# Reordering the turn of a Taylor linear-attention stage on TensorE and VectorE

### What is the reference?

```python
x = x + _L0_attn_ref(_layernorm(x, axis=-1), Wq, Wk, Wv, Wo)
# inside: b=1, l=4096, N_HEADS=16, FEAT=16, HEAD_DIM=64, CHUNK=128
def taylor_exp(x):      # (b, h, l, f) -> (b, h, l, 1 + f + f*f)
    x2 = (x[..., :, None] * x[..., None, :]).reshape(*x.shape[:-1], f * f) / r2
    return jnp.concatenate([ones, x / rrd, x2 / rd], axis=-1)
def step(carry, xs):    # one chunk of 128 rows
    S, z = carry
    qi, ki, vi = xs
    attn = jnp.einsum('bhid,bhjd->bhij', qi, ki) * mask
    num = jnp.einsum('bhij,bhje->bhie', attn, vi) + jnp.einsum('bhid,bhde->bhie', qi, S)
    den = attn.sum(-1) + jnp.einsum('bhid,bhd->bhi', qi, z)
    yi = num / (den[..., None] + EPS)
    S = S + jnp.einsum('bhjd,bhje->bhde', ki, vi)
    z = z + ki.sum(2)
    return ((S, z), yi)
return y @ Wo.T         # y: 4096 x 1024, Wo.T: 1024 x 256
```

### What was edited?

The order of the turn's items changes on TensorE and ScalarE, and with it that of the ring's banks: the transpose of x goes from behind the first scores to the end of the turn and runs four chunks ahead in place of three; the second join goes from between the two transposes of keys and queries to in front of them; the second half of the values goes from between the transposes of y to behind the first half. On VectorE `rest_of_keys` goes behind the second state update, and `last_products` in front of the third. The statistics of x, eight chunks in one place of each of three turns, are taken as four there and four behind `last_products`.

```diff
     PER_TURN = (NT - SECOND) // TURNS
+    PER_GAP = PER_TURN // 2
...
-        TURN = [("sc", 1, 0), ("xT", 3, 0), ("out", 0, 0), ("p", -1, 0), ("jn", 0, 0), ("a", 1, 0), ("a", 1, 1),
-                ("sc", 1, 1), ("out", 0, 1), ("a", 1, 2), ("a", 1, 3), ("bk", 2, 0), ("jn", 0, 1), ("bq", 2, 0),
-                ("qk", 3, 0), ("v", 3, 0), ("jn", 0, 2), ("yT", 0, 0), ("v", 3, 1), ("yT", 0, 1)]
-        ORDER = [(kind, i + lag, part) for i in range(-3, NT + 1) for kind, lag, part in TURN
+        TURN = [("sc", 1, 0), ("out", 0, 0), ("p", -1, 0), ("jn", 0, 0), ("a", 1, 0), ("a", 1, 1),
+                ("sc", 1, 1), ("out", 0, 1), ("a", 1, 2), ("a", 1, 3), ("jn", 0, 1), ("bk", 2, 0), ("bq", 2, 0),
+                ("qk", 3, 0), ("v", 3, 0), ("v", 3, 1), ("jn", 0, 2), ("yT", 0, 0), ("yT", 0, 1), ("xT", 4, 0)]
+        ORDER = [(kind, i + lag, part) for i in range(-4, NT + 1) for kind, lag, part in TURN
...
                          (keep_causal, 1, (0,)), (add_state, 0, (0,)), (norm, 4, ()), (scale, 0, (1,)),
-                         (rest_of_keys, 2, ()), (add_state, 0, (1,)), (keep_causal, 1, (1,)), (rest_of_queries, 2, ()),
-                         (add_state, 0, (2,)), (last_products, 3, ()), (rest_of_y, 0, (0,)),
+                         (add_state, 0, (1,)), (rest_of_keys, 2, ()), (keep_causal, 1, (1,)), (rest_of_queries, 2, ()),
+                         (last_products, 3, ()), (add_state, 0, (2,)), (rest_of_y, 0, (0,)),
                          (rest_of_y, 0, (1,))]
...
                             if i < TURNS:
-                                statistics(dve, SECOND + i * PER_TURN, SECOND + (i + 1) * PER_TURN)
+                                t0 = SECOND + i * PER_TURN
+                                statistics(dve, t0, t0 + PER_GAP)
+                            if i == TURNS:
+                                other_inverses(dve)
+                            round_piece(dve, i - TURNS - 1)
+                        if 0 <= i < TURNS and step is last_products:
+                            t0 = SECOND + i * PER_TURN
+                            statistics(dve, t0 + PER_GAP, t0 + PER_TURN)
                             if i == TURNS - 1:
                                 dve.wait_ge(six_done, NT)
                                 other_variances(dve)
-                            if i == TURNS:
-                                other_inverses(dve)
-                            round_piece(dve, i - TURNS - 1)
```

### What did one profiled run look like?

One profiled execution on the slowest core, in us unless ns is written; L12 is line 12 of the kernel. 1 busy time (PEld: TensorE's weight loads), 2 busy tenths in 40 slices (PEclk: granted clock), 3 DMA queues, 4 the chain that ended last, 5 costly groups with the idle time before them and its releaser, 6 DMA issues. The chain is left out here.

```text
span 1673.1 us, 42293 instructions; the slowest of 8 cores (1668.2 to 1673.1 us)
## 1 busy us (share of the span) xinstructions
PE 1577.4 (94%) x17798; PEld 1175.1 (70%) x17798; DVE 1331.1 (80%) x2209; ACT 971.7 (58%) x1391; POOL 394.6 (24%) x338
## 2 busy tenths in 40 slices
PE   6999999999999999789999799997878999999987
PEld 4788888888888888689999667776753444444443
DVE  6888888888887777678887567778677999999927
ACT  5444444444444444388776565563733787778772
POOL 1000000000000000189998475644100000000001
PEclk9999999999999999999999999999986999999999
DMA  5000000000000000300000000000353333333000
GB/s 168 2 3 15 14 14 14 15 13 14 15 11 2 3 2 3 97 14 1 2 1 1 23 1 1 1 1 1 110 160 55 55 62 62 62 62 65 2 2 13
DMA packets 34284, 48.58 MB, mean 29 GB/s; under 512 B 7288, under 2 KB 25472, under 8 KB 32640
## 3 DMA queue, kind: packets, MB, share of 16 engines
q1 hardware_dynamic: 34096, 45.86, 11.9%
HBM read 32.28 MB, written 12.32 MB: 27 GB/s over the span
## 5 line engine op out<-in xcount | busy, mean ns | idle before, releaser
L2406 DVE TENSOR_REDUCE soft_pm<-soft_ring 128x1 f32<-128x1024 f32 x256 | 310.5, 1223 | 27.8 <-PE soft_ring L2470 21.8
L2392 ACT ACTIVATE x_X<-soft_ring 128x1024 f32<-128x1024 f32 x256 | 262.3, 1025 | 100.6 <-PE soft_ring L2480 97.9
L627 ACT ACTIVATE tay_qaT<-tay_ring 128x512 f32<-128x512 f32 x128 | 69.6, 597 | 178.7 <-PE tay_ring L726 178.6
L2507 PE MATMUL soft_acc<-x_X,x_V 128*32 128x256 f32 x2048 | 164.7, 394 | 1.7 <-ACT x_X L2392 0.8
L637 ACT ACTIVATE tay_pk<-tay_sc 128x1024 f32<-128x1024 f32 x64 | 65.7, 1026 | 88.8 <-PE tay_ob L113 88.5
L2480 PE MATMUL soft_ring<-soft_q,soft_k 50*128 50x512 f32 x384 | 96.0, 496 | 0.0
L877 POOL TENSOR_TENSOR tay_piece<-tay_piece,tay_inv 128x256 f32<-128x256 f32 (+1 forms) x18 | 11.0, 611 | 359.1 <-DVE tay_inv L873 359.1
L2470 PE MATMUL soft_ring<-soft_k,soft_q 48*128 48x512 f32 x384 | 89.0, 462 | 1.9 <-DVE soft_pm L2406 1.9
L2507 PEld LDWEIGHTS soft_acc<-x_X,x_V 128*32 128x32 f32 x2048 | 40.5, 108 | 67.8 <-issue 60.5
L113 PEld LDWEIGHTS tay_jn<-tay_vt,z_quant 128*64 128x64 f32 x1984 | 65.5, 137 | 22.4 <-issue 18.3
L113 PE MATMUL tay_jn<-tay_vt,z_quant 128*64 128x65 f32 x1984 | 78.2, 226 | 2.0 <-DVE tay_S L504 2.0
(11 more groups left out here) (423 smaller groups left out, 4672.2 us busy)
## 6 DMA issues: line engine op xcount, KB each, us to landing
soft_k<-k SPq DMA_DIRECT2D x72, 128.0 KB, 3.8
k<-x_parts SPq DMA_DIRECT2D x16, 512.0 KB, 3.9
x_X<-in_x SPq DMA_DIRECT2D x3, 1024.0 KB, 16.4
quantized<-tay_piece SPq DMA_DIRECT2D x18, 128.0 KB, 1.7
z_quant<-quantized SPq DMA_DIRECT2D x6, 384.0 KB, 7.4
soft_q<-q SPq DMA_DIRECT2D x72, 32.0 KB, 3.6
x_k<-k SPq DMA_DIRECT2D x18, 128.0 KB, 4.0
x_we<-in_We SPq DMA_DIRECT2D x8, 256.0 KB
```

Of the source, the lines that this page charges most:

```text
L627: act.activation(own[:, :, r * PAIR:r * PAIR + PAIR, :], ring[:, BANK["a", n, part], :].rearrange("p (j c t) -> p j c t", j=2, t=P), ACT.S ...
L2392: act.activation(pk[:, t % 2, 2 * half:2 * half + 2, :], ring[:, SLOT["sc", t, half], :, :], ACT.Exp).then_inc(exp_done, 1)
L2406: dve.tensor_reduce(pm[h % 2][:, qt, kb:kb + 1], ring[:, SLOT["max", h, qt, kb], :, :], axis=AX.XY, op=ALU.max).then_inc(max_done, 1)
L2507: last = pe.matmul(acc[h % 2][CG * j:CG * j + CG, QUERIES[part]], g.V[:, tile, h, :], pk[:, t % 2, j, QUERIES[part]], start=s == 0 and par ...
```

### What were the times without the change?

| | before |
|---|---|
| three timed runs | 1680.62, 1681.76, 1751.67 us (median 1681.76) |
| profiled execution, its own time | 1674.88 us |
| span of its slowest core | 1673.1 us (cores 1668.2 to 1673.1) |
| busy over the span | TensorE 1577.4 us (94%), VectorE 1331.1 (80%), ScalarE 971.7 (58%), GpSimd 394.6 (24%) |
| 80 to 380 us | TensorE 296.74, VectorE 250.35, ScalarE 140.55 us busy of 300, granted clock 1.00 |
| 380 to 680 us | TensorE 294.96, VectorE 231.86, ScalarE 141.18 us busy of 300, granted clock 1.00 |
| idle of TensorE, 80 to 680 us, longest entry | 5.9 us in 26 waits, ahead of the transpose of x |

### What did the forecast say?

The prediction took TensorE to bound the first 700 us, where the change is; net 0.38 us, about 0.1 and 0.1 to 0.2 sum to 0.6 us per turn, times 31, 19 us, giving 1662 us, range 1651 to 1676.

### Did it help?

Faster: a run takes 1.1% less time than it did.

The changed kernel takes 1662.32 us (median of 4 runs, 1658.24 to 1793.02), the kernel before 1681.19 us beside it (median of 4): ratio 0.989, 95% interval 0.9847 to 0.9933. The change saves 18.9 us, or 1.1%. Each median includes one disturbed run (1793.02 and 1751.67 us), which the ratio leaves out.

The account below looks back on a forecast made before the run.

Parts of the forecast that it names:

- What bounds the stage: First 700 us: TensorE bounds the stage, busy 296.7 of 300 us between 80 and 380 us; only shortening its own sequence counts.
- 0.6 us per turn, 19 us in all: Loop of the first stage: the savings on TensorE sum to 0.6 us per turn, times 31, 19 us.
- The transpose of x, called a matter of switches: Between scores and outputs on TensorE: 0.65 us goes, at most 0.27 returns behind y's transposes, net 0.38 us per turn.
- The values' second half, 0.1 to 0.2 us by its steps: On TensorE: the values' second half leaving its place between the transposes of y saves another 0.1 to 0.2 us per turn.
- The second join, about 0.1 us and refilling: On TensorE: the second join leaving its place between two transposes saves one switch, about 0.1 us, and refilling.
- VectorE's margin: VectorE, last join's state update to take_opposite: 6.8 us, ending some 0.6 us before the next first join needs it.
- the way to the slower side: Negative VectorE margin: first join waits about 1 us longer per turn, losing 0.4 us; 1694 us. Over 2% slower: chance 0.01.
- The statistics, perhaps 1 us gained: First three turns: taking the statistics of x in fours spares perhaps 1 us in all.

### Why was the prediction right in time and where its sum was not?

The prediction was 1662 us, 1651 to 1676; the kernel takes 1662.3 us. Its time and direction held, its account of the causes only in part, and that the two times agree so closely is luck: a cause was misnamed, a term was worth nothing, and of the measured 18.9 us the traces show only 15.4 in the layer that changed.

**The main cause.** About half of the gain, 0.28 to 0.29 of 0.59 us per turn, is a wait of TensorE that the new order of the ring takes away. The ring is three PSUM banks that the items of a turn take one after the other, so an item waits until the item three places ahead of it has been read. Ahead of the transpose of x that was the first half of y's transpose, which VectorE read late. In the changed kernel it is the second half of the values, which ScalarE reads early.

**What bounds the stage: right.** The prediction said that TensorE's own sequence sets the first layer's time. With the change a turn is 20.59 us in place of 21.18, and the last chunk of the layer is added to x 15.4 us earlier, while everything behind takes 974 us as against 973.

**0.6 us per turn, 19 us in all: right per turn, too high in turns.** Measured are 0.59 us per turn. The prediction multiplied by 31, but only 26 of the 31 steps between output projections get shorter by that, which makes 15.3 us, and the layer gave back 15.4. The turn in which VectorE takes the variances of the later chunks lasts 21.4 us in both kernels, and the last turns have no values or transpose of x to compute: there one set of scores waits 1.65 us for VectorE's rest of the queries, where it was 0.34 before.

**The transpose of x, called a matter of switches: the cause was misnamed.** The prediction saw 0.65 us between scores and outputs go, at most 0.27 come back, and credited the net 0.38 to moving the transpose. The steps now show 0.65 gone and 0.21 back, 0.44. But 0.28 of that is the wait, which the move by itself does not take away. VectorE read y's first half only behind the state update and `last_products`. With that one read moved ahead of `last_products` on VectorE and nothing changed on TensorE, the step from scores to outputs fell from 0.86 to 0.57 us and the kernel took 1666.4 us against 1675.0, ratio 0.9937, over half of the change's 0.989. Moving the transpose of x alone, the move that the prediction valued most, made the kernel slower, 1703.0 us, because it then waited 1.13 us for the same read. Where the wait is already gone, moving it is worth 0.16 us a turn: between scores and outputs one switch of shape stands in place of two, and behind the transposes of y, which have its own shape, it adds none. With it alone put back into the changed kernel a turn took 20.72 us in place of 20.58 (ratio to the kernel before 0.9902, which the times alone do not tell from 0.989).

**The values' second half, 0.1 to 0.2 us by its steps: wrong in size and in kind.** Its own steps are worth nothing (6.39 against 6.38 us from the first product of queries and keys to the scores). What it does is to put the values' second half, which ScalarE reads early, three places ahead of the transpose of x in the ring. With the values moved and `last_products` taken ahead of the third state update, and nothing else, the ratio was 0.9933 and the wait gone: the transpose of x started 0.50 us before VectorE began to read y's first half. The prediction never followed the ring, so it did not see that the move of the transpose needs that of the values. In the changed kernel, too, the transpose starts at 219.75 us and VectorE's read of y at 221.23; in the old ring's order it would have had to wait for that read. The errors of +0.06 us in the transpose's term, -0.1 to -0.2 in this one and +0.05 in the join's nearly cancelled.

**The second join, about 0.1 us and refilling: right.** With this move alone the turn loses 0.15 us (2.30 to 2.14 us from the last differences to the first product of queries and keys), ratio 0.9968 with an interval up to 1.0004. The three parts, 0.28 of wait, 0.16 of the transpose and 0.15 of the join, make the 0.59.

**VectorE's margin: right.** The prediction held that the chain from the last join over the state update to the next first join would still end 0.6 us early. It takes 6.8 us as reckoned and ends 0.84 us early, so the way to the slower side did not open.

**The statistics, perhaps 1 us gained: not borne out.** With this regrouping alone, in the old order, the kernel got slower, ratio 1.0035: the statistics stand in front of VectorE's read of y's transpose, and in one turn, in which ScalarE also waits for the variances before it copies y out of the bank, TensorE waits 3.87 us. In the new order the second four stand where VectorE waits for the last join anyway. The changed kernel with the old grouping was not run, so what the grouping gives there stays open.

The rule behind the shape switches is in the Trainium skill, "TensorEngine Tiling (Array Packing)", Key Properties: changing the tiling mode drains TensorE. The trace agrees in kind: a step of 0.12 us inside the scores becomes 0.21 at the switch to the outputs' shape. It fits the join's 0.15 us and the transpose's 0.16, each of which has one switch less, though both are more than the 0.09 us of that one switch, and no run splits off what the rest is. It does not touch the 0.28 us, which no switch has a part in.

### What carries over to other kernels?

When an item in a busy engine's sequence shows even 0.2 us of idle with another engine named, look up which buffer it waits for before pricing the place it stands in; in a rotating ring, the order of items decides who waits for whom. Moving an item that carries such a wait brings the wait along, and can lengthen it: change first the item three places ahead or the reader that frees its bank. And a small idle time repeated in nearly 30 turns is found by comparing starts of neighbouring rows, as a busy share of 99% hides it. When such a gain is added up, count the turns that really have it: here 26, not 31.

### What did the runs show of the hardware?

Two neighbours of the same array shape also pay. Where products follow a run of transposes, both with the shape 128x128, the first step of the products is 0.32 us where a plain one is 0.23 to 0.24 (217.80 to 218.12 us, then 218.35, in the kernel before). And eight transposes of y in a row with the step into the scores take 1.03 us, while two runs of four took 0.41 and 0.53 us, 0.94 in all. Joining the two runs of y therefore gained nothing, though it removed such a step from transposes to products. But eight transposes of keys and queries in a row (0.85 us) took less than two runs of four (0.59 and 0.42 us), where a join of another shape had stood between.
